# Attention by a timetable: one score product and one row maximum a tick, row sums on GpSimd, row shifts from ScalarE

## The diff under test

- The order of the attention phase comes from times in "ticks", sorted: one max product (14 ticks ahead) and one scores product (1.5 ticks ahead) in each tick, 16 ticks to a group, and the other steps at times of their own. Before, 16 maxima were spread over the group one ahead of the scores, and two scores ran ahead.
- GpSimd adds up all four key blocks (three additions for each pair of heads, where it was two), so "attend" has one set of four products with ones, where it had two. It now stands 4.4 ticks into the next group.
- The maxima lie as 8 columns (2 heads x 4 query blocks), turned by one transpose into 8 rows of 128, where four transposes gave 2 rows of 512. ScalarE negates 8x128 and issues one transfer for them itself; before, SyncE issued two.
- Seven exponential buffers, given out in another order; `u_buf` is gone and `bv_cols` shares an exponential buffer.
- The split of the source weights is made in two halves of the columns, and the first keys wait for their own part only; ScalarE issues two, not three, of the first group's key stacks.

```diff
-NB = 6
-
-AHEAD = 2
-SLOTS = (0, 1, 2, 3, 4, 5, 0, 1, 4, 5, 2, 3, 0, 1, 4, 5)
+NB = 7
+
+MAX_LEAD, SCORE_LEAD = 14, 1.5
...
+def unit_buffers():
+
+    free, slots, before, last = list(range(NB)), [], [], {}
+    for g in range(NG):
+        for i in range(8):
+            if i == 2 and g > 0:
+                free += [slots[8 * (g - 1) + n] for n in (2, 3, 6, 7)]
+            if i == 7:
+                free += [slots[8 * g + n] for n in (0, 1, 4, 5)]
+            slots.append(free.pop(0))
+            before.append(last.get(slots[-1]))
+            last[slots[-1]] = 8 * g + i
+    return slots, before
+
+
+SLOTS, UNIT_BEFORE = unit_buffers()
+
+
+def attention():
+
+    out = []
+
+    def at(when, *steps):
+        out.extend((when, len(out) + n, s) for n, s in enumerate(steps))
 
     def chain(name, count, *key):
         return [(name, *key, i) for i in range(count)]
 
-    out = []
...
+    def project(g, c, half, p):
+
+        t = 16 * g
+        if half == 0:
+            at(t + 2.3, ("mask_bias", c))
+        at(t + (1.5 if half == 0 else 0), ("q", p))
+        at(t + 2, ("out_q", p))
+        at(t + 4.8, ("k", p, 0))
+        at(t + 6.8, ("k", p, 1))
+        at(t + 4.6, ("hi_q", p))
+        at(t + 5.6, ("hi_k", p))
+        at(t + 7.1, ("lo_k", p))
+        at(t + 9.1, ("stack", p, 0))
...
+    for j in range(16 * NG):
+        at(j - MAX_LEAD, ("max", j // 16, j // 4 % 4, j % 4))
+    for g in range(NG):
+        for a in range(2):
+            at(16 * g + 8 * a - 5.4, ("shift", g, a))
+            at(16 * g + 8 * a - 4.2, ("neg", g, a))
+    for m in range(2 * NU):
+        at(m - SCORE_LEAD, ("scores", m))
+
+    for g in range(NG):
+        t = 16 * g
+        for a in range(2):
+            for i in range(3):
+                at(t + (3.2, 3.8, 7.6, 11.3, 14.6, 15.7)[3 * a + i], ("e_add", g, a, i))
+        at(t + 10.6, ("attend", g, 0))
+        at(t + 20.4, ("attend", g, 1))
+        at(t + 20.2, ("out_o", g))
+        at(t + 21.8, ("turn_s", g))
+        at(t + 21.6, ("recip", g))
+        at(t + 22.9, ("spread", g))
+        at(t + 25, ("turn_r", g))
+        at(t + 25.5, ("norm_u", g))
+        at(t + 27.2, ("hi_u", g))
...
-        for s in range(8):
-            at(s + 0.25, *scores(16 * g + 2 * s + AHEAD, 1))
-            at(s + 0.75, *scores(16 * g + 2 * s + AHEAD + 1, 1))
-        if g + 1 < NG:
-            for i in range(16):
-                at(i / 2, *maxes(g + 1, i, 1))
-            at(4.25, ("shift", g + 1, 0))
-            at(4.75, ("neg", g + 1, 0))
-            slots_next[0.25].append(("shift", g + 1, 1))
-            slots_next[0.75].append(("neg", g + 1, 1))
...
-        at(0.75, ("e_add", g, 0, 0))
-        at(1.75, ("e_add", g, 0, 1))
-        at(4.75, ("e_add", g, 1, 0))
-        at(5.75, ("e_add", g, 1, 1))
-        at(5.25, ("attend", g, 0))
-        at(7.5, ("attend", g, 1))
-        slots_next[0].append(("out_o", g))
...
-        UB, OS, SS = s1("u_buf", [128, S]), s1("o_sb", [128, S]), s1("sum_sb", [128, S])
-        ON = s1("ones_sb", [128, 128])
+        OS, SS = s1("o_sb", [128, S]), s1("sum_sb", [128, S])
+        ON = s1("ones_sb", [128, HD])
...
-        MR, NM, OR = shift_rows[96:97, :, :], shift_rows[0:2, 0, :], shift_rows[64:65, 0, :]
-        MX = s1("mx", [128, 2, 4, 4])
+        MR, NM, OR = shift_rows[96:97, :, :], shift_rows[0:8, 0, 0:128], shift_rows[64:65, 0, :]
+        MX = s1("mx", [128, 2, 2, 2, 4])
...
-            return sem(f"ld_nm{g % 2}{a}"), 32 * (g // 2 + 1)
+            return sem(f"ld_nm{g % 2}{a}"), 16 * (g // 2 + 1)
...
-                    if g > 0 or h == 3:
+                    if g > 0 or h > 1:
                         stack_k(engine, g, h)
-                elif kind == "neg":
-                    _, g, a = step
-                    sp.wait_ge(sem("nm"), COUNT[step])
-                    for h in range(2):
-                        engine.dma_start(f32(QS[97:98, g % 2, 2 * a + h, :]), f32(NM[h:h + 1, :])).then_inc(
-                            sem(f"ld_nm{g % 2}{a}"), 16)
...
-                    turns([(ps[0:2, 128 * q:128 * q + 128], MX[:, g % 2, q, 2 * a:2 * a + 2]) for q in range(4)],
-                          sem("mx_t"))
+                    turns([(ps[0:8, 0:128], MX[:, g % 2, a, :, :].rearrange("p h q -> p (h q)"))], sem("mx_t"))
                 elif kind == "scores":
                     m = step[1]
...
-                                                EB[:, SLOTS[(8 * g + 4 * (i // 2) + k) % 16], i % 2, :],
+                                                EB[:, SLOTS[8 * g + 4 * (i // 2) + k], i % 2, :],
                                                 start=k == 0, stop=k == 3)
                     if part == 1:
+                        pe.wait_ge(sem("e_add"), COUNT["e_add", g, 1, 2])
                         ps = own_bank(step)
                         for i in range(4):
-                            engine.matmul(ps[32 * i:32 * i + 32, :], ON[:, 0:32],
-                                          EB[:, SLOTS[(8 * g + 4 * (i // 2) + 3) % 16], i % 2, :],
-                                          start=True, stop=False)
-                        pe.wait_ge(sem("e_add"), COUNT["e_add", g, 1, 1])
-                        for i in range(4):
-                            ins = engine.matmul(ps[32 * i:32 * i + 32, :], ON[:, 0:32], ES[:, i // 2, i % 2, :],
-                                                start=False, stop=True)
+                            ins = engine.matmul(ps[32 * i:32 * i + 32, :], ON[:, :], ES[:, i // 2, i % 2, :],
+                                                start=True, stop=True)
                     ins.then_inc(sem("av"), 1)
...
-                    copy(NM[:, :], bank(("shift", *step[1:]))[0:2, :], scale=-1.0).then_inc(sem("nm"), 1)
+                    copy(NM, bank(("shift", *step[1:]))[0:8, 0:128], scale=-1.0).then_inc(sem("nm"), 1)
+                    _, g, a = step
+                    act.wait_ge(sem("nm"), COUNT[step])
+                    row = QS[97:98, g % 2, 2 * a:2 * a + 2, :].rearrange("r h (q s) -> r (h q) s", q=4)
+                    engine.dma_start(f32(row), f32(NM)).then_inc(sem(f"ld_nm{g % 2}{a}"), 16)
                 elif kind == "scores":
                     n, i = divmod(step[1], 2)
                     act.wait_ge(sem("s_t"), step[1] + 1)
-                    if n < NB:
+                    m = UNIT_BEFORE[n]
+                    if m is None:
                         act.wait_ge(sem("wt_lo"), 1)
-                        act.wait_ge(sem("ws_lo"), 2)
+                        act.wait_ge(sem("ws_lo"), 4)
                         act.wait_ge(sem("wo_lo"), 1)
                         act.wait_ge(sem("bo_t"), 1)
                     else:
-                        m = max(m for m in range(n) if SLOTS[m % 16] == SLOTS[n % 16])
                         act.wait_ge(*burst_done(m // 8, m % 4 // 2))
-                        if m % 4 < 3:
-                            act.wait_ge(sem("e_add"), COUNT["e_add", m // 8, m // 4 % 2, m % 4 // 2])
-                    copy(EB[:, SLOTS[n % 16], i, :], YP[:, i, :], ACT.Exp, scale=HD ** -0.5).then_inc(sem("exp"), 1)
+                        act.wait_ge(sem("e_add"), COUNT["e_add", m // 8, m // 4 % 2, max(m % 4 - 1, 0)])
+                    copy(EB[:, SLOTS[n], i, :], YP[:, i, :], ACT.Exp, scale=HD ** -0.5).then_inc(sem("exp"), 1)
...
-                        first = EB[:, SLOTS[n % 16], :, :]
+                        first = EB[:, SLOTS[n], :, :]
                     else:
-                        pool.wait_ge(sem("e_add"), COUNT["e_add", g, a, 0])
+                        pool.wait_ge(sem("e_add"), COUNT["e_add", g, a, i - 1])
                         first = ES[:, a, :, :]
-                    engine.tensor_tensor(ES[:, a, :, :], first, EB[:, SLOTS[(n + 1 + i) % 16], :, :], ALU.add).then_inc(
+                    engine.tensor_tensor(ES[:, a, :, :], first, EB[:, SLOTS[n + 1 + i], :, :], ALU.add).then_inc(
                         sem("e_add"), 1)
                 elif kind == "hi_u":
```

More of the change, by code:

```diff
@@ new lines, with chain, next_x @@
+SLOTS, UNIT_BEFORE = unit_buffers()
[3 more added lines that the diff above has]
+        out.extend((when, len(out) + n, s) for n, s in enumerate(steps))
+    def chain(name, count, *key):
+        return [(name, *key, i) for i in range(count)]
+    def project(g, c, half, p):
[10 more added lines that the diff above has]
+        at(t + 9.1, ("stack", p, 0))
+        at(t + 13.1, ("stack", p, 1))
+        at(t + 13.5, ("bias_row", p))
+        at(t + 14, ("stack", p, 2), ("stack", p, 3))
+        if half == 0:
+            at(t + 8, ("v", c, 0, 0))
+            at(t + 12.4, ("v", c, 0, 1))
+            at(t + 12.1, ("out_v", c, 0))
+            return
+        at(t + 7.6, ("y", c, 0, 0))
+        at(t + 8.5, ("out_y", c, 0, 0))
+        at(t + 9.3, ("y", c, 0, 1))
+        at(t + 10.3, ("out_y", c, 0, 1))
+        at(t + 12, ("v", c, 1, 0))
+        at(t + 13.7, ("v", c, 1, 1))
+        at(t + 13.9, ("out_v", c, 1))
+    def next_x(b, t):
```

(137 more changed lines are left out.)

1 line of the change is left out of this document (removed).

## The program it belongs to

```python
# eight sequences of 512 tokens; x has 256 columns, ctx 512; 8 heads of 32
n = layernorm(x)
k, v = split((ctx @ W_src.T + b_src) * mask)
q = (n @ W_tgt.T + b_tgt) * mask
p = softmax(where(mask, q @ k.T / sqrt(32), -inf))          # for each head
x = x + concat([n, p @ v]) @ W_out.T + b_out
# then a mixture of 16 gated experts (top 8 of 16) and a shared one on every token
m = layernorm(x)
c = top-8 sigmoid gate weights of l2norm(m) @ l2norm(gate_w).T, normalised
x = x + sum_e c_e * (silu(m @ w_gate_e) * (m @ w_up_e)) @ w_down_e + shared(m)
```

## Baseline

| | |
|---|---|
| median of 3 runs | 1160.85 us (1156.33 to 1162.71) |
| profiled execution: its time, its span | 1152.71 us, 1150.8 us |
| mean granted TensorE clock | 0.972 |
| busy over the span | PE 1068.2 us (93%), DVE 694.1 (60%), ACT 445.1 (39%), POOL 280.5 (24%) |
| first product of the experts starts | 526.03 us |
| 0 to 50 us | PE 26.61 us, clock 0.84 |
| 50 to 100 us | PE 40.65 us, clock 0.88 |
| 100 to 400 us | PE 278.95 us, DVE 213.85, ACT 157.50, POOL 166.65, clock 1.00 |
| 450 to 550 us | PE 83.89 us, clock 0.99, then 0.84 |
| 600 to 800 us | PE 200.00 us |

### Profiler output for the unedited kernel

One profiled execution on the slowest core, in us unless ns is written; L12 is line 12 of the kernel. 1 busy time (PEld: TensorE's weight loads), 2 busy tenths in 40 slices (PEclk: granted clock), 3 DMA queues, 4 the chain that ended last, 5 costly groups with the idle time before them and its releaser, 6 DMA issues.

```text
span 1150.8 us, 15114 instructions
## 1 busy us (share of the span) xinstructions
PE 1068.2 (93%) x5462; PEld 801.0 (70%) x5462; DVE 694.1 (60%) x1399; ACT 445.1 (39%) x803; POOL 280.5 (24%) x167
## 2 busy tenths in 40 slices
PE   5688899999898999879999999999999999999997
PEld 3454666666666665437778888888888888888886
DVE  5476767675858655735855556556556465565443
ACT  2144545454545555452443323232333232322322
POOL 3254556565555564331420000000000000000000
PEclk9798999999999999988989999999999999999999
DMA  5521323332423222312422212122022121230320
GB/s 175 161 79 44 102 73 107 77 106 74 107 72 106 59 57 62 91 43 78 137 57 97 68 47 81 39 66 81 21 97 69 46 75 46 66 82 20 95 72 18
DMA packets 67146, 87.89 MB, mean 76 GB/s; under 512 B 12448, under 2 KB 32560, under 8 KB 67072
## 3 DMA queue, kind: packets, MB, share of 16 engines
q1 hardware_dynamic: 65840, 85.03, 25.9%
q10 hardware_dynamic: 1232, 1.90, 0.5%
HBM read 56.97 MB, written 4.46 MB: 53 GB/s over the span
## 4 chain that ended last, share of the span: by engine, by line
PE 51%; DVE 3%; ACT 1%; issue 0%; DMA 0%; POOL 0%; DVEq 0%; ACTq 0%
PE ps L608 33%; PE pst L608 16%; PE ps L614 2%; DVE qb L1212 1%; PE ps L715 1%; DVE qb L1207 1%; DVE hl L1214 0%; ACT hh L812 0%; DVE rs_a L984 0%; DVE xm L1149 0%; DMA out_x<-ob 0%; PE pst L704 0%; ACT weights L812 0%; DVE rs_b L986 0%; DVE st L1133 0%
## 5 line engine op out<-in xcount | busy, mean ns | idle before, releaser
L608 PE MATMUL ps<-x_h,weights 128*128 128x512 f32 x1088 | 368.1, 399 | 0.8 <-DVE x L1072 0.8
L1079 DVE TENSOR_REDUCE mx<-ps 128x1 f32<-128x512 f32 x256 | 171.8, 683 | 131.1 <-PE ps L687 130.9
L608 PEld LDWEIGHTS ps<-x_h,weights 128*128 128x128 f32 x1088 | 207.1, 190 | 51.1 <-DVE x L1072 1.1
L812 ACT ACTIVATE e_buf<-pst 128x512 f32<-128x512 f32 x256 | 150.3, 597 | 192.6 <-PE pst L704 155.0
L608 PE MATMUL ps<-x_l,weights 128*128 128x512 f32 x544 | 216.2, 397 | 0.0
L812 ACT ACTIVATE hh<-qb 128x512 fp32r<-128x512 f32 x136 | 86.0, 632 | 302.6 <-DVE qb L1212 290.4
L608 PE MATMUL pst<-hh,weights 128*128 128x512 f32 x544 | 196.9, 403 | 0.0
L1207 DVE TENSOR_TENSOR qb<-ps,sg 128x512 f32<-128x512 f32 x136 | 93.9, 691 | 155.4 <-PE ps L608 150.9
L1214 DVE TENSOR_TENSOR hl<-qb,hh 128x512 fp32r<-128x512 f32 x136 | 94.1, 692 | 95.0 <-ACT hh L812 95.0
L704 PE MATMUL pst<-q_stack,k_stack 98*128 98x512 f32 x256 | 110.2, 432 | 18.8 <-ACT e_buf L812 10.4
L687 PE MATMUL ps<-k_stack,q_stack 97*128 97x512 f32 x256 | 110.2, 433 | 13.9 <-DVE mx L1079 12.8
(11 more groups left out here) (142 smaller groups left out, 1403.6 us busy)
## 6 DMA issues: line engine op xcount, KB each, us to landing
cb<-combine_scratch SPq DMA_DIRECT2D x128, 256.0 KB, 3.3
q_stack<-q_h SPq DMA_DIRECT2D x128, 64.0 KB, 2.0
k_stack<-k_h SPq DMA_DIRECT2D x122, 64.0 KB, 2.0
ctx_raw<-in_ctxT SPq DMA_DIRECT2D x7, 1024.0 KB, 6.9
x<-in_x SPq DMA_DIRECT2D x8, 512.0 KB, 4.4
q_stack<-q_l SPq DMA_DIRECT2D x64, 64.0 KB, 2.0
out_x<-ob SPq DMA_DIRECT2D x16, 256.0 KB, 2.2
k_stack<-k_l SPq DMA_DIRECT2D x61, 64.0 KB, 2.0
```

What stands on the lines that cost most here:

```text
L608: ins = engine.matmul(dst, lhsT, rhs, start=start and n == 0, stop=stop and n == len(terms) - 1)
L812: return engine.activation(dst, src, func, **kw)
L1079: engine.tensor_reduce(MX[:, g % 2, q, h:h + 1], bank(step), AX.X, ALU.max).then_inc(sem("max"), 1)
```

## Timing with the edit

Change in run time: -2.4%.

The changed kernel takes 1131.02 us (median of 4 runs, 1130.72 to 1132.70) against 1159.44 us before: ratio 0.9758, interval 0.9727 to 0.9788.

A forecast was written before the change was run, and what follows sets the result against it. The prediction took TensorE to bound the attention phase: 1160.85 us less 22 us of work and 9 us of waits, plus 3 us for slowed VectorE work, gives 1133 us, with 1110 to 1156 us holding it 8 times in 10.

The forecast's parts named there:

- 22 us for work: Attention phase: work taken off TensorE, 14 us from row-sum products and 8 us from transposes, together 22 us.
- That TensorE bounds the attention phase: Attention phase, to near 526 us: TensorE busy 279 of 300 us bounds it; experts untouched, all difference arises before.
- One set of products with ones less gives 14 us: Row sums: one set of products goes from each of 16 groups, sets starting 0.86 us apart, giving 14 us.
- GpSimd's 32 more additions cost 3 us: GpSimd: 32 additions of 2.39 us lift its share to about 73%; delayed normalisation and maxima on VectorE charged 3 us.
- the row sums would wait for the third addition: Way to the slower side: fixed order makes TensorE stand behind late steps, such as row sums awaiting the third addition.
- Four transposes become one, 8 us: Row shift: four transposes of maxima become one, 32 times; three quarters of 0.35 us each saved, 8 us.
- 9 us of waits won in the steady part: Attention phase: waits for row-97 transfer (6.5 us) and last maximum (6.0 us) shrink, 9 us won; start and end none.
- more than five ticks ahead of its scores: Attention order: the shift now stands more than five ticks ahead of its scores, a reason for the waits won.
- The way to 1166 us: Attention phase: TensorE behind late steps or slowed VectorE, 0.13 us in 256 ticks, 33 us; slower by over 0.5%: 0.09.

## Afterwards

### Why the time fell, and where the prediction was right and wrong

| row sums \ row shift | four transposes, two transfers by SyncE | one transpose, one transfer by ScalarE |
|---|---|---|
| two sets of products, two additions | 1134.5 us | 1118.1 us |
| one set, three additions | 1151.1 us | 1131.0 us (the change) |

These four kernels share the new order; the kernel before took 1157 to 1159 us.

The main cause: the new order of the steps, with its seventh buffer and its shorter start, is worth 22 us and the new row shift 16 to 20 us, and the new row sums cost 13 to 17 us. The forecast of 1133 us met the measured 1131.0 us by luck in part. It took off 22 us for work and 9 us for waits and added 3 us for slowed VectorE work. The runs show about 24, 28 to 32 and 26 us: two errors of some 20 us each, in opposite directions. Below, the middle is the stretch from the first to the last scores product.

- **That TensorE bounds the attention phase and all of the difference falls before the experts**: right. The first product of the experts moved by 21.9 us, as the span did.
- **One set of products with ones less gives 14 us**: right. Two kernels that differ only by this set are 13.3 us apart (1118.1 and 1104.7 us).
- **GpSimd's 32 more additions cost 3 us, since GpSimd is busy for 73% only**: GpSimd's share became 76%, but the cost is the step that failed most. Without the third additions alone the changed kernel takes 1104.7 us, so they cost 26.3 us. The mechanism was the forecast's own: while an addition runs, some of VectorE's instructions between SBUF tiles wait for its end (one on four columns took 1.94 us where the same kind takes 0.15), and the maxima queue behind them, the products for the maxima behind those. The size was read from one row, the normalisation of 256 columns at 1.32 us. The third additions do lengthen it, from 0.995 to 1.261 us. The larger part is in small instructions that the forecast did not count: a variance step on four columns went from 0.158 to 1.941 us and one of the three Newton steps from 0.150 to 0.765 us. Together the small steps took 18 us more from 100 to 400 us, and the normalisation 5 us more. TensorE's idle time in the middle is 13.0 us longer with the third additions, 11.2 us of it in waits for maxima. The other part was not thought of: its busy time is 10.5 us longer for the same products, at a granted clock of 0.96 against 0.98. The clock of the whole execution was 0.965 to 0.969 in all four runs with the third additions and 0.976 to 0.977 in all four without them; from 200 to 300 us it was 0.97 against 1.00. What a low clock costs is seen in the last groups of the changed kernel: after TensorE had been busy for 0.69 us of three behind the maxima, the clock fell from 1.00 to between 0.50 and 0.75 for 14 us, and products that take 0.40 to 0.50 us took 0.63 and 0.79. Such a fall stands there without the third additions too, so it shows the price of a stand and not of the additions. The forecast also feared that the row sums would wait for the third addition; no such wait stands in the middle. The Trainium skill, page "SBUF — State Buffer", section "SBUF: two separate sides", calls the port pair that the two engines share "an exclusive lock" that is held for the whole instruction, taken by VectorE in a two-port mode, or with two SBUF inputs against a GpSimd instruction that reads SBUF. The trace agrees: maxima read from PSUM stay at 0.68 us in the kernels before and after, and the held-up instruction ended 0.02 us after the addition.
- **Four transposes become one, 8 us**: right but short. The four hold TensorE for 0.36 us until the next product, the one for 0.03 us, which is 10.5 us for 32. The forecast took three quarters of the 0.35 us, as if each transpose cost the same; by starts of products the one that stays costs far less than a quarter.
- **9 us of waits won in the steady part, by the timetable and the transfer without SyncE's queue; none for start and end**: undersized, and put in the wrong place. With the timetable, its buffers and the start alone the kernel takes 1134.5 us. Its first scores product starts 10.8 us sooner, and TensorE idles for 29.8 us in the middle where it did for 42.0; in the traces these two make up its 22 us. The forecast's reasons from the order were misread. It had the row shift more than five ticks ahead of its scores; in the new list it stands 3.9 ticks ahead, with 3 other scores products between, where 5 or 6 stood between before. And maxima and scores alternated one by one before as well. In the changed kernel the idle time in the middle is 43.2 us again: there the waits moved from the transfer (6.5 us to none) to the maxima (7.8 to 17.7 us). Putting SyncE back as the issuer costs 6 us and brings 7.0 us of waits for the transfer; putting back the four transposes and two transfers as well costs 20.1 us. The row shift as a whole was thus worth 16 to 20 us, about twice the 8 us that its saved work was put at.
- **The way to 1166 us, TensorE behind slowed VectorE work**: it was real, 26 us of the feared 33, and what it was set against was larger than forecast, so the time still fell.

Open: how the 22 us of the new order divide. The start, the seventh buffer and the new places of the other steps were not run apart, save one piece of the start. Among these places are the second products with V, which stand 5 scores products later than before, and the normalisation of the next sequence, spread over 24 ticks where it took 16. With the output bias moved up in the kernel before, the start was 5.0 us shorter and the time 1156.7 us against 1157.7 (ratio 0.9957 to 1.0008), so that shorter start by itself showed no gain, with room for one of up to 5 us. The four combinations also do not add up exactly: the row sums cost 16.7 us beside the old shift and 13.0 beside the new one. Some of the slack that the new shift frees may pay for the additions; no run shows it.

### What to carry to other kernels

Before work is moved to GpSimd because it has room, count the VectorE instructions between SBUF tiles that can fall under it, small ones too, and what stands behind each. Here 2.4 us additions on an engine with a quarter of its time free cost 26 us, twice the 13 us of the TensorE products that they replaced. When a change has several parts, a result near the forecast does not confirm the parts; undoing each one alone showed a kernel 13 us quicker than the change. A small transfer that a product waits for may belong on the engine that makes its data, if the usual issuer has a list of other waits ahead of it: here that was worth 6 us. And before a reason such as "it now stands further ahead" goes into a forecast, count the steps in both lists: here the row shift had come closer.

### What the runs showed of the hardware that was not expected

- A VectorE instruction on 128x4 elements can wait for the end of a GpSimd addition of 2.40 us: 1.94 us, ending within 0.02 us of it, against 0.15 us alone. Statistics of 256 columns in SBUF never did: 0.40 to 0.43 us in 20 cases.
- The same 2276 products of the middle were busy for 393.2 us at a granted clock of 0.96 and for 382.7 us at 0.98. That short stands so cost a second time, in the products after them, is the reading of these two traces.
- From the start of a transpose of 8 columns to the next max or scores product it was 0.03 us, from that of four of 2 columns 0.36 us. Where the products with V followed, it was 0.20 and 0.53 us, again 0.33 us apart.
